# Idle work for TensorE, kept rows, four probability banks and new instruction orders in a graph-attention kernel

## Chip, cores and metric

The kernel runs on the eight cores of one Trainium2 chip. Each core computes its own share of the rows and no core waits for another. The time is device microseconds of the slowest core, the median over executions.

## What is computed

`x` is 4096x256, `adj` is 4096x4096, both float32. With `h` the rectified layer norm of `x` and 32 graphs of 64 nodes in the first 2048 rows:

```python
mask = graph_id[:, None] == graph_id[None, :]
query = x @ Wq.T + bq
key = x @ Wk.T + bk
value = x @ Wv.T + bv
a = jnp.where(mask, query @ key.T * scale, 0.0)
scores = (a + b + edge_encoding) * jnp.where(mask, 1.0, -1000000.0)
softmax = jax.nn.softmax(scores, axis=-1) * mask
return softmax @ value
```

Here `x` is `h`, and `b` and `edge_encoding` are both `adj`. Rows behind the last pointer (2048 to 4095) all fall into one graph. The result is added to the input `x`.

## The kernel before

A core owns 512 rows in four tiles of 128: tiles 0 and 1 ("big") lie in the last graph of 2048 nodes, tiles 2 and 3 ("small") in graphs of 64. For a big tile the mask holds over 2048 columns, which come in four chunks of 512; for a small tile it holds in a block on the diagonal. The other 2048 or more columns ("outside") count only for the maximum and the sum of the softmax.

The stages are these. SyncE issues all loads in the order in which its queue is written (line 325 on): the first two key tiles, the weights `prep_sb`, the other key tiles, then the adjacency rows. VectorE takes the statistics of a group of key tiles, GpSimd raises to the power -1/2 (`root`, line 379), and ScalarE and GpSimd normalise and rectify (`normalise`). TensorE projects the weights into `G` (line 1031), turns the rows (`turn`, line 1063), makes queries from them (`queries`), and forms the scores of the big tiles chunk by chunk (`scores_high`, `scores_low`, lines 1082 and 1087). To keep float32 accuracy with the faster rounded format, turned rows and queries are split in a high part, rounded by ScalarE (`round_turned`, `take_query`), and a low part, the rest, by VectorE or GpSimd (`split_turned`, line 729; `split_query`, line 736).

VectorE reduces each chunk while it adds the adjacency rows (`score`, line 747); `in_min` is read out behind it. It takes the minima of the outside columns (`min_off`, line 759). When both chunk minima and outside minima are known, ScalarE takes the exponentials with sums (`exp_big`, line 557; `exp_off`, line 565; `exp_small`). TensorE turns the probabilities in eight pairs of key tiles (`turn_probs`, line 1118) into two banks, `turn_bank[1]`; VectorE and ScalarE copy them out (`take_probs`, `split_probs`); TensorE multiplies them with the rows (`attend`, line 1138). Pairs 5, 6 and 7 run in split form, three products for one. At the end stand the value rows (`value_rows`, line 1165), the division of the sums (`weigh`, `divide`, lines 787 to 826), the bias, the residual and four stores (line 353).

Each engine runs its list of instructions in the order in which the code calls these helpers; the semaphores say what each waits for. There is no scheduler. In the parts of an engine's program the order is thus written out by hand, and the change is mostly in these lists. `WARM = 8` products of `ident` (line 1026) stand ahead of everything on TensorE.

## Time and profile before

| | us |
|---|---|
| median of 3 runs | 65.83 (65.0 to 65.98) |
| the profiled execution | 65.33 |
| its span, core 0 | 63.5 |
| spans of its cores 0 to 7 | 63.5, 62.8, 60.9, 63.5, 60.2, 63.1, 63.3, 62.4 |

The span runs from the first to the last instruction of a core; the execution's time also holds what lies around it (1.83 us here). Timelines name an engine, the line of kernel.py and the operation, and merge neighbours of one kind ("x8"). A matrix product in float32 is two passes, so counts of TensorE in the trace are twice those of the program. In brackets stands how long the engine was idle and what released it. The page is of core 0; the queries for other cores are of the same execution.

### The profile page before, as it was taken

The page shows a single profiled execution, that of the slowest core. Times are in us where ns is not written, and L with a number is a line of the kernel's source. Part 1 is how long each engine was busy: PE and PEld are TensorE (multiplying, and loading weights), DVE is VectorE, ACT ScalarE, POOL GpSimd, SP SyncE. Part 2 cuts the span into 40 slices and gives each one's busy share as a digit, 9 for nine tenths or more (in the row PEclk, how much of TensorE's full clock was granted, in tenths as well). Part 3 has the DMA queues.
Part 4 walks back from the last instruction along what each step waited for, and adds up shares of the span by engine and source line. Part 5 has one row for each costly group of instructions (what it writes and reads, how often), then busy time and mean ns, then how long its engine had stood idle before and what let it go on. Part 6 is the DMA issues. An engine that isn't in the chain of part 4 may idle for free.

```text
span 63.5 us, 991 instructions; the slowest of 8 cores (60.2 to 63.5 us)
## 1 busy us (share of the span) xinstructions
PE 51.6 (81%) x278; PEld 44.0 (69%) x278; DVE 46.7 (74%) x148; ACT 40.4 (64%) x80; POOL 33.4 (53%) x58
## 2 busy tenths in 40 slices
PE   0996999998999999709998799999999999970000
PEld 0994779985867888307886688989899999840000
DVE  4734079699999990599768998899999988794000
ACT  0043606999297949920699999979999999220000
POOL 5004116689898995960009399997980005904000
PEclk9999999999999999999999999999999999999555
DMA  0798999999999999999999997100000000004320
GB/s 0 178 281 155 355 237 338 392 307 226 320 374 320 337 366 289 339 314 337 351 361 346 351 304 279 72 10 10 0 0 0 0 0 0 10 0 151 104 96 5
DMA packets 3692, 12.57 MB, mean 198 GB/s; under 512 B 354, under 2 KB 866, under 8 KB 2914
## 3 DMA queue, kind: packets, MB, share of 16 engines
q1 hardware_dynamic: 3680, 12.46, 61.6%
q8 instruction: 4, 0.07, 0.4%
q14 instruction: 6, 0.05, 0.4%
q10 hardware_dynamic: 2, 0.00, 0.0%
HBM read 11.93 MB, written 0.52 MB: 196 GB/s over the span
## 4 chain that ended last, share of the span: by engine, by line
DMA 40%; SPq 20%; DVE 15%; issue 5%; POOL 5%; ACT 4%; POOLq 0%; DVEq 0%
DMA adj_sb<-adj 40%; DVE adj_sb L759 11%; SPq L345 6%; SPq L332 5%; SPq L328 3%; ACT adj_sb L565 3%; SPq L349 2%; POOL xo L427 2%; SPq L346 2%; POOL out_sb L423 1%; SPq L340 1%; POOL out_sb L433 1%; DVE PT_lo L862 1%; DVE PT_hi L857 1%; ACT prep_sb L647 1%
## 5 line engine op out<-in xcount | busy, mean ns | idle before, releaser
L759 DVE TENSOR_SCALAR_CACHE_REDUCE adj_sb<-adj_sb 128x1024 f32<-128x1024 f32 (+1 forms) x8 | 14.0, 1746 | 2.8 <-DMA adj_sb<-adj 2.8
L565 ACT ACTIVATE adj_sb<-adj_sb,off_bound 128x1024 f32<-128x1024 f32 (+1 forms) x8 | 12.6, 1575 | 0.3 <-DVE off_bound L765 0.3
L1138 PE MATMUL turn_bank<-PT,xk 128*128 128x256 f32 x40 | 9.7, 384 | 0.6 <-DVE PT L857 0.6
L379 POOL TENSOR_TENSOR rstd<-var_eps,half 128x2 f32<-128x2 f32 (+1 forms) x6 | 5.2, 873 | 7.5 <-DVE minus_mean L717 7.5
L703 DVE BATCH_NORM_STATS2 moments<-xk 128x6 f32<-128x256 f32 x16 | 5.7, 412 | 4.2 <-DMA xk<-x_keys 4.2
L1138 PEld LDWEIGHTS turn_bank<-PT,xk 128*128 128x128 f32 x40 | 7.2, 190 | 1.7 <-DVE PT L857 0.8
L518 ACT ACTIVATE xk<-xk,shift,rstd 128x256 f32<-128x256 f32 x11 | 6.2, 601 | 2.9 <-POOL shift L383 2.9
L1082 PE MATMUL score_bank<-hT_hi,Q_hi 128*128 128x512 f32 x16 | 5.3, 421 | 2.3 <-DVE in_min L747 2.0
L747 DVE CUSTOM_DVE_ANT_0 adj_sb<-score_bank,adj_sb 128x512 f32<-128x512 f32 x8 | 5.4, 685 | 0.9 <-PE score_bank L1087 0.9
L1082 PEld LDWEIGHTS score_bank<-hT_hi,Q_hi 128*128 128x128 f32 x16 | 2.6, 189 | 3.8 <-DVE in_min L747 2.9
L557 ACT ACTIVATE adj_sb<-adj_sb,bound 128x512 f32<-128x512 f32 (+1 forms) x6 | 5.2, 862 | 0.0
L1087 PE MATMUL score_bank<-hT_hi,Q_lo 128*128 128x512 f32 x16 | 5.1, 403 | 0.0
L1026 PE MATMUL query_bank<-ident 128*128 128x128 f32 x16 | 3.8, 431 | 1.7 <-POOL ident L363 1.7
L533 ACT CAST hT_hi<-turn_bank 128x512 fp32r<-128x512 f32 (+1 forms) x10 | 4.5, 499 | 1.0 <-PE turn_bank L1063 1.0
L1087 PE MATMUL score_bank<-hT_lo,Q_hi 128*128 128x512 f32 x16 | 5.0, 391 | 0.0
L1063 PE MATMUL turn_bank<-ident,xk 128*128 128x128 f32 x32 | 4.8, 293 | 0.0
L1063 PEld LDWEIGHTS turn_bank<-ident,xk 128*128 128x128 f32 x32 | 4.1, 152 | 1.0 <-ACT xk L518 0.3
L525 ACT COPY hT<-turn_bank 128x256 f32<-128x256 f32 (+1 forms) x6 | 2.5, 450 | 3.6 <-PE turn_bank L1063 3.6
L1118 PE MATMUL turn_bank<-ident,adj_sb 128*128 128x128 f32 x32 | 4.7, 273 | 0.0
L1026 PEld LDWEIGHTS query_bank<-ident 128*128 128x128 f32 x16 | 3.5, 330 | 1.7 <-POOL ident L363 1.7
L1118 PEld LDWEIGHTS turn_bank<-ident,adj_sb 128*128 128x128 f32 x32 | 3.9, 141 | 0.7
L1031 PE MATMUL score_bank<-prep_sb 128*128 128x256 f32 x8 | 3.8, 654 | 0.6 <-DMA prep_sb<-prep 0.6
(115 smaller groups left out, 120.0 us busy)
## 6 DMA issues: line engine op xcount, KB each, us to landing
adj_sb<-adj SPq DMA_DIRECT2D x6, 1024.0 KB, 21.4
adj_sb<-adj SPq DMA_DIRECT2D x4, 512.0 KB, 14.1
xk<-x_keys SPq DMA_DIRECT2D x3, 512.0 KB, 9.5
prep_sb<-prep SPq DMA_DIRECT2D x1, 514.0 KB, 4.8
xk<-x_keys SPq DMA_DIRECT2D x2, 256.0 KB, 4.8
xo<-x_own SPq DMA_DIRECT2D x1, 512.0 KB, 13.4
out<-out_sb SPq DMA_DIRECT2D x4, 128.0 KB, 3.1
wv_sb<-wv_t SPq DMA_DIRECT2D x1, 384.0 KB, 19.1
```

The source lines that it names most:

```text
L379: pool.tensor_tensor(rstd[:, s], var_eps[:, s], half[:, 0:1].broadcast_to([P, len(t)]), ALU.pow).then_inc(rstd_ready, 1)
L518: act.activation(h_tile(t), x_tile(t), ACT.Relu, bias=shift[:, t:t + 1], scale=rstd[:, t:t + 1]).then_inc(h_ready, 1)
L565: act.activation(s, s, ACT.Exp, bias=off_bound[:, t:t + 1], scale=-OFF_SCALE, accum_out=sums[:, t, n:n + 1]).then_inc(off_summed[t], 1)
L703: last = dve.bn_stats(moments[:, i, :], x_tile(i))
L747: dve.tensor_tensor_reduce(a, score_bank[t][:], a, -2.0, BIG, ALU.add, ALU.min, in_min[:, t, c:c + 1]).then_inc(scored[t], 1)
L759: dve.tensor_scalar(a, a, 1.0, None, ALU.mult, ALU.min, accum_out=off_min[:, i, k:k + 1]).then_inc(off_done[i], 1)
L1026: pe.matmul(query_bank[:, 0:P], ident[:], ident[:], start=True, stop=True)
L1063: last = pe.transpose(turn_bank[g % 2][i][:, cols(k)], h_tile(t)[:, cols(i)], ident[:])
L1082: pe.matmul(bank, Q_hi[:, j, q], hT_hi[:, j, keys], start=(j == 0), stop=False)
L1087: last = pe.matmul(bank, a[:, j, q], b[:, j, keys], start=False, stop=(b is hT_lo and j == KD - 1))
L1118: last = pe.transpose(prob_bank[p % 2][:, cols(k * BT + t)], adj_sb[:, t, cols(2 * p + k)], ident[:])
L1138: last = pe.matmul(acc_bank[i][:, 0:BW], a[:, k, cols(i)], b[:, k * BW:(k + 1) * BW], start=(p == 0 and k == 0), stop=(p == PAIRS - 1 and ...
```

## The change

Six things change together.

1. TensorE multiplies a cleared tile `calm` instead of `ident`: 7 products from VectorE's first clear on, 3 after the first rows, 2 after the means, 2 after the root and 1 after the shift. The projection is in two halves, the first turn between them.
2. Loads: the own big rows are no longer loaded twice. `h_own` holds their normalised form, and `xk` keeps the rows for the residual. The weights `wv_sb` come last, the blocks on the diagonal of the small tiles by themselves (`diag`).
3. Probabilities are turned into four banks (`turn_bank[1]` and `score_bank`), pairs in a new order, and a tile or half of the accumulator at a time. The pairs in split form stay 5, 6 and 7; rounding their rows goes from ScalarE to GpSimd (`round_rows`).
4. Semaphores of turned rows, queries and `G` are kept for each half. Tiles normalised by GpSimd are turned before they are rectified: `evacuate` and `split_turned` rectify as they copy.
5. Weights and division of the big tiles (`weigh`, `divide_big`) and their bias go to GpSimd; both small tiles finish on VectorE. Small queries are copied by VectorE. Each big tile's outside exponential is one instruction.
6. Stores: tile 1 from ScalarE's queue, tiles 2, 3, 0 from SyncE's. The orders of all engines are written anew.

TensorE, start of the program. The rows are line, operation, destination<-inputs, shape and count; banks carry their number. Before:

```order
L1026 MATMUL query_bank<-ident 128x128 x8
L1031 MATMUL score_bank0<-prep_sb 128x256 x4
L1063 MATMUL turn_bank00<-ident,xk 128x128 x2
L1063 MATMUL turn_bank01<-ident,xk 128x128 x2
L1040 MATMUL small_bank<-prep_sb 128x1 x4
L1076 MATMUL query_bank<-hT_32,G 128x256 x4
```

After:

```order
L1180 MATMUL query_bank<-calm 128x128 x7
L1180 MATMUL query_bank<-calm 128x128 x8
L1186 MATMUL score_bank0<-prep_sb 128x256 x2
L1245 MATMUL turn_bank00<-ident,h_own 128x128 x2
L1245 MATMUL turn_bank01<-ident,h_own 128x128 x2
L1186 MATMUL score_bank1<-prep_sb 128x256 x2
L1196 MATMUL turn_bank11<-prep_sb 128x1 x4
L1275 MATMUL query_bank<-hT_32,G 128x256 x2
L1275 MATMUL small_bank<-hT_32,G 128x256 x2
```

Eight more products stand ahead of the first half of the projection (`score_bank0`), and the second half stands behind the first turn.

VectorE around the last score reductions (`ISA` with `in_min`; `off_min` is an outside minimum of tile 0 of 1024 columns). Before:

```order
L759 TENSOR_SCALAR adj_sb,off_min<-adj_sb 128x1024
L729 TENSOR_TENSOR hT_lo<-turn_bank01,hT_hi 128x512
L747 ISA adj_sb,in_min<-score_bank0,adj_sb 128x512
L747 ISA in_min 128x1
L747 ISA adj_sb,in_min<-score_bank1,adj_sb 128x512
L747 ISA in_min 128x1
L759 TENSOR_SCALAR adj_sb,off_min<-adj_sb 128x1024
L765 TENSOR_SCALAR off_bound<-off_min 128x1
L747 ISA adj_sb,in_min<-score_bank0,adj_sb 128x512
```

After:

```order
L883 ISA adj_sb,in_min<-score_bank0,adj_sb 128x512
L883 ISA in_min 128x1
L860 SCALAR_TENSOR_TENSOR hT_lo<-turn_bank01,hT_hi 128x512
L883 ISA adj_sb,in_min<-score_bank1,adj_sb 128x512
L883 ISA in_min 128x1
L895 TENSOR_SCALAR adj_sb,off_min<-adj_sb 128x1024 x2
L883 ISA adj_sb,in_min<-score_bank0,adj_sb 128x512
L883 ISA in_min 128x1
L901 TENSOR_SCALAR off_bound<-off_min 128x1
L883 ISA adj_sb,in_min<-score_bank1,adj_sb 128x512
L883 ISA in_min 128x1
L906 TENSOR_REDUCE bound<-in_min 128x1
L875 TENSOR_SCALAR Q_small<-query_bank,c_col 128x256
```

Both outside minima stand behind the reduction (2,1), and the bound of tile 0 behind the last reduction.

VectorE at the end, from the copies of the attended rows on. Before:

```order
L916 COPY AT_big<-turn_bank01 128x256
L834 SCALAR_TENSOR_TENSOR out_sb<-wv_sb,in_raw,small_bank 128x256
L809 TENSOR_REDUCE off_raw<-sums 128x2
L813 TENSOR_TENSOR in_sum<-in_raw,factor 128x2
L815 TENSOR_TENSOR off_sum<-off_raw,factor 128x2
L818 TENSOR_TENSOR total<-in_sum,off_sum 128x2
L821 RECIPROCAL recip<-total 128x2
L823 TENSOR_TENSOR scale<-factor,recip 128x2
L834 SCALAR_TENSOR_TENSOR out_sb<-wv_sb,in_raw,query_bank 128x256
L842 SCALAR_TENSOR_TENSOR out_sb<-out_sb,scale,xo 128x256
L851 SCALAR_TENSOR_TENSOR out_sb<-score_bank0,scale,xo 128x256
L851 SCALAR_TENSOR_TENSOR out_sb<-score_bank1,scale,xo 128x256
```

After, from the sum of the small tiles on:

```order
L923 TENSOR_REDUCE in_raw<-sums 128x2
L994 TENSOR_TENSOR PT_lo<-score_bank1,PT_hi 128x512
L931 TENSOR_TENSOR in_sum<-in_raw,factor 128x2
L944 SCALAR_TENSOR_TENSOR off_sum<-sums,factor,in_sum 128x1 x2
L984 COPY AT_big<-turn_bank00 128x256
L984 COPY AT_big<-turn_bank01 128x256
L952 SCALAR_TENSOR_TENSOR h_small<-query_bank,factor,h_small 128x256
L944 SCALAR_TENSOR_TENSOR total<-sums,factor,off_sum 128x1 x2
L960 RECIPROCAL recip<-total 128x2
L952 SCALAR_TENSOR_TENSOR h_small<-small_bank,factor,h_small 128x256
L968 SCALAR_TENSOR_TENSOR out_sb<-h_small,recip,xo 128x256 x2
L977 SCALAR_TENSOR_TENSOR out_sb<-turn_bank11,scale,xo 128x256
L977 SCALAR_TENSOR_TENSOR out_sb<-turn_bank10,scale,xo 128x256
L829 UNCONDITIONAL_BRANCH
L1077 CAST g_ptr<-g_ptr_id 128x33
```

and beside it GpSimd, from the third rounding on:

```order
L457 CAST h_hi<-xk 128x512
L459 TENSOR_TENSOR h_lo<-xk,h_hi 128x512
L505 TENSOR_TENSOR off_z<-off_bound,u 128x2
L508 TENSOR_SCALAR row_z<-off_z,bound 128x1 x2
L512 TENSOR_TENSOR lag<-row_z,bound 128x2
L512 TENSOR_TENSOR lag<-row_z,off_z 128x2
L542 TENSOR_SCALAR xo<-wv_sb,in_part 128x256
L545 TENSOR_TENSOR xo<-xo,xk 128x256
L553 TENSOR_SCALAR h_small<-wv_sb,in_sum 128x256 x2
L542 TENSOR_SCALAR xo<-wv_sb,in_part 128x256
L545 TENSOR_TENSOR xo<-xo,xk 128x256
```

The tiny sums of the big tiles have left VectorE, and row-wide bias sums stand beside its last instructions.

The core of the diff:

```diff
-    SPLIT = PAIRS - 3
-    SPLIT_TILE = 2 * SPLIT
-    WARM = 8
+    SPLIT = (5, 6, 7)
+    CALM = 7
 
     EXPS = (slice(0, CH), slice(CH, 2 * CH), slice(2 * CH, H))
+    EXP_OF = (0, 0, 1, 1, 2, 2, 2, 2)
...
-        prob_bank = turn_bank[1]
+        prob_bank = [*turn_bank[1], *score_bank]
...
+            h_own = sb("h_own", [P, BT, D], to=regular)
...
+        def residual(i):
+
+            return xk[:, i, :] if i < BT else xo[:, i, :]
...
+            load_prep()
+            load_x(1)
+            load_x(2)
+            load_x(3)
...
+            load_x(4)
...
+            load_own()
...
+            load_off(0)
+            load_diag(0)
+            load_off(1)
+            load_diag(1)
+            load_small(0, 0)
+            load_small(0, 1)
+            load_small(1, 0)
+            load_small(1, 1)
+            load_values()
+            store(2)
+            store(3)
+            store(0)
             sp.wait_ge(stored, OT * 16)
...
+                def round_rows(p):
...
+                    pool.wait_ge(rows_split[n], 1)
+                    pool.tensor_tensor(h_lo[:, 2 * n:2 * n + 2, :], rows, h_hi[:, 2 * n:2 * n + 2, :].bitcast(F32),
+                                       ALU.subtract).then_inc(rows_split[n], 1)
+
+                def rectify(g):
...
+                def weigh(i):
...
+                    pool.tensor_tensor(off_z[:, s], off_bound[:, s], u[:, s], ALU.add).then_inc(weigh_step[i], 1)
...
+                    for t in range(i * BT, (i + 1) * BT):
+                        pool.tensor_scalar(row_z[:, t:t + 1], off_z[:, t:t + 1], bound[:, t:t + 1], None, ALU.min
+                                           ).then_inc(weigh_step[i], 1)
...
+                    for n, part in enumerate((bound, off_z)):
+                        pool.tensor_tensor(lag[:, n, s], row_z[:, s], part[:, s], ALU.subtract
+                                           ).then_inc(weigh_step[i], 1)
...
+                def divide_big():
...
+                    pool.tensor_tensor(in_sum[:, s], in_raw[:, s], factor[:, 0, s], ALU.mult
...
+                    pool.tensor_tensor(off_sum[:, s], sums[:, s, len(EXPS)], factor[:, 1, s], ALU.mult
...
+                    pool.tensor_tensor(total[:, s], in_sum[:, s], off_sum[:, s], ALU.add
...
+                    pool.tensor_tensor(recip[:, s], total[:, s], minus_one[:, 0:1].broadcast_to([P, BT]), ALU.pow
...
+                    pool.tensor_tensor(scale[:, s], factor[:, 0, s], recip[:, s], ALU.mult
...
+                    pool.tensor_tensor(in_part[:, s], in_sum[:, s], recip[:, s], ALU.mult
...
+                def add_bias(i):
...
+                    pool.wait_ge(sum_step[0], 7)
+                    pool.tensor_scalar(xo[:, i, :], bv_bc, in_part[:, i:i + 1], 0.0, ALU.mult, ALU.add
+                                       ).then_inc(biased[i], 1)
+                    pool.wait_ge(biased[i], 1)
+                    pool.tensor_tensor(xo[:, i, :], xo[:, i, :], residual(i), ALU.add).then_inc(biased[i], 1)
...
+                def weigh_bias(t):
...
+                    pool.tensor_scalar(h_small[:, t, :], bv_bc, in_sum[:, BT + t:BT + t + 1], 0.0, ALU.mult, ALU.add
+                                       ).then_inc(weighed_bias[t], 1)
...
+                round_rows(5)
...
+                weigh(0)
+                round_rows(6)
+                divide_big()
+                round_rows(7)
+                weigh(1)
+                add_bias(1)
+                weigh_bias(0)
+                weigh_bias(1)
+                add_bias(0)
...
+                def evacuate(to, bank, g, done):
+
+                    if NORM_ON_POOL[g]:
+                        act.activation(to, bank, ACT.Relu).then_inc(done, 1)
+                    else:
+                        act.copy(to, bank).then_inc(done, 1)
...
+                def factors(i):
+
+                    act.wait_ge(weigh_step[i], 3 + BT)
+                    s = slice(i * BT, (i + 1) * BT)
+                    act.activation(factor[:, :, s], lag[:, :, s], ACT.Exp).then_inc(factor_ready[i], 1)
...
+                factors(0)
...
+                factors(1)
                 exp_off(3, 1)
...
+                store(1)
...
+                    dve.scalar_tensor_tensor(out=hT_lo[:, i, s], in0=bank, scalar=0.0,
+                                             in1=hT_hi[:, i, s].bitcast(F32), op0=ALU.max,
+                                             op1=ALU.subtract).then_inc(hT_lo_ready[g][i], 1)
...
-            for _ in range(WARM):
-                pe.matmul(query_bank[:, 0:P], ident[:], ident[:], start=True, stop=True)
...
+            def run_calm(n):
+
+                for _ in range(n):
+                    pe.matmul(query_bank[:, 0:P], calm[:], calm[:], start=True, stop=True)
...
+            def project(i):
...
-                                     prep_sb[:, o, W_Q + i * P:W_Q + (i + 1) * P],
+                    last = pe.matmul(score_bank[i][:, 0:D], prep_sb[:, o, W_Q + i * P:W_Q + (i + 1) * P],
                                      prep_sb[:, o, W_K:W_K + D], start=(o == 0), stop=(o == KD - 1))
...
+                last.then_inc(G_psum[i], 1)
+
+            run_calm(CALM)
...
+                calm_after_x(3)
+                calm_after_mean(2)
+                calm_after_root(2)
+                calm_after_shift(1)
+                project(0)
                 turn(0)
+                project(1)
                 fold_bias()
```

## Rows read from the trace of the kernel before

**Rows 1.** All cores: us of the span, mean granted TensorE clock.
```profile
core 0: 63.5 us, clock 0.963
...
core 3: 63.5 us, clock 0.967
core 4: 60.2 us, clock 0.993
```

**Rows 2.** TensorE's timeline, core 0: start us, us, engine, line, operation, out<-in, count.
```profile
1.68 3.78 PE L1026 MATMUL query_bank<-ident 128*128 128x128 f32 x16 [1.68 <-POOL ident L363]
6.03 3.78 PE L1031 MATMUL score_bank<-prep_sb 128*128 128x256 f32 x8 [0.57 <-DMA prep_sb<-prep]
9.60 1.06 PE L1063 MATMUL turn_bank<-ident,xk 128*128 128x128 f32 x4
...
28.63 0.73 PE L1082 MATMUL score_bank<-hT_hi,Q_hi 128*128 128x512 f32 x2 [2.04 <-DVE in_min L747]
```

**Rows 3.** TensorE's timeline, core 4, the projection.
```profile
6.21 2.00 PE L1031 MATMUL score_bank<-prep_sb 128*128 128x256 f32 x8 [1.04 <-DMA prep_sb<-prep]
```

**Rows 4.** VectorE's timeline, core 0, first outside minimum.
```profile
26.14 1.22 DVE L759 TENSOR_SCALAR_CACHE_REDUCE adj_sb<-adj_sb 128x1024 f32<-128x1024 f32 x1 [2.31 <-DMA adj_sb<-adj]
```

**Rows 5.** VectorE's timeline, core 3, from the second landing to S.
```profile
10.99 0.75 DVE L703 BATCH_NORM_STATS2 moments<-xk 128x6 f32<-128x256 f32 x2 [5.49 <-DMA xk<-x_keys]
...
20.84 0.69 DVE L747 CUSTOM_DVE_ANT_0 adj_sb<-score_bank,adj_sb 128x512 f32<-128x512 f32 x1 [0.20 <-PE score_bank L1087]
...
32.95 0.69 DVE L747 CUSTOM_DVE_ANT_0 adj_sb<-score_bank,adj_sb 128x512 f32<-128x512 f32 x1 [0.47 <-PE score_bank L1087]
33.56 0.08 DVE L747 DVE_READ_ACCUMULATOR2_ANT in_min<- 128x1 f32 x1
```

**Rows 6.** TensorE's timeline, core 3, from the second queries on.
```profile
32.63 1.89 PE L1076 MATMUL query_bank<-hT,G 128*128 128x256 f32 x8
...
36.02 1.99 PE L1138 MATMUL turn_bank<-PT,xk 128*128 128x256 f32 x8 [0.56 <-DVE PT L857]
...
55.42 1.89 PE L1165 MATMUL score_bank<-wv_sb,AT_big 128*128 128x256 f32 x8
```

**Rows 7.** VectorE's timeline, core 3, plain and three-operand splits.
```profile
16.37 0.74 DVE L729 TENSOR_TENSOR hT_lo<-turn_bank,hT_hi 128x256 fp32r<-128x256 f32 x2
17.11 0.88 DVE L736 SCALAR_TENSOR_TENSOR Q_lo<-query_bank,c_col,Q_hi 128x256 fp32r<-128x256 f32 x2
```

**Rows 8.** Costliest groups, core 0: busy us, mean ns, idle before.
```profile
L759 DVE TENSOR_SCALAR_CACHE_REDUCE adj_sb<-adj_sb 128x1024 f32<-128x1024 f32 (+1 forms) x8 | 14.0, 1746 | 2.8 <-DMA adj_sb<-adj 2.8
...
L557 ACT ACTIVATE adj_sb<-adj_sb,bound 128x512 f32<-128x512 f32 (+1 forms) x6 | 5.2, 862 | 0.0
```

**Rows 9.** ScalarE's timeline, core 3, the last exponential.
```profile
52.52 1.99 ACT L565 ACTIVATE adj_sb<-adj_sb,off_bound 128x2048 f32<-128x2048 f32 x1
```

**Rows 10.** VectorE's timeline, core 3, the end.
```profile
52.72 0.15 DVE L815 TENSOR_TENSOR off_sum<-off_raw,factor 128x2 f32<-128x2 f32 x1
...
55.49 0.70 DVE L815 TENSOR_TENSOR off_sum<-off_raw,factor 128x2 f32<-128x2 f32 x1
...
57.52 0.87 DVE L851 SCALAR_TENSOR_TENSOR out_sb<-score_bank,scale,xo 128x256 f32<-128x256 f32 x2
```

**Rows 11.** GpSimd's timeline, core 3, from the small rows on.
```profile
33.34 0.46 POOL L410 TENSOR_TENSOR diag<-adj_sb,keep_in 128x128 f32<-128x128 f32 x1 [2.42 <-DMA adj_sb<-adj]
...
38.19 1.28 POOL L452 TENSOR_TENSOR out_sb<-xk,w_bc 128x512 f32<-128x512 f32 x1
...
45.08 0.20 POOL L463 TENSOR_TENSOR u<-out_sb,w_bc 128x4 f32<-128x4 f32 x1
45.22 2.52 POOL L402 TENSOR_TENSOR h_lo<-xk,h_hi 128x512 fp32r<-128x512 f32 x2
...
54.75 1.42 POOL L427 TENSOR_TENSOR xo<-xo,out_sb 128x256 f32<-128x256 f32 x2
```

**Rows 12.** SyncE's timeline, core 3, the stores.
```profile
57.63 3.15 SPq L353 DMA_DIRECT2D out<-out_sb  x4
```

1051 lines of the change are left out of this document (590 added, 461 removed).

## The prediction

> **What bounds the kernel now.** I read the spans of all cores first, since the time is that of the slowest. The eight spans fall into kinds: core 4 needs 60.2 us, cores 0 and 3 both 63.5 [rows 1]. A profile of core 0 alone would mislead here, so I asked for the timelines of the other cores too.
>
> On core 0 TensorE is what lags. Its eight warm-up products (16 passes) end at 5.46, and the projection of the weights, eight passes, takes 3.78 us from 6.03 to 9.81, so that the first turn starts only at 9.60, though its rows were ready before 8 [rows 2]. On core 4 the same eight passes take 2.00 us [rows 3]. The one is TensorE's 1.2 GHz, the other its 2.4 GHz; before both, the engine had run 3.5 to 3.8 us of warm-up and waited for the weights. So whether the clock is up when the weights land differs between cores: a full-speed projection ends 1.8 us sooner. Later core 0 has a second hole: VectorE waits 2.31 us for the first adjacency rows outside the block, with a split and two score reductions queued behind it [rows 4], and TensorE waits 2.04 us for them [rows 2]. Core 4 has neither hole, and is 3.3 us shorter.
>
> Core 3 has the same span from another cause. Its second group of rows lands 5.49 us after VectorE asked, at 10.99 [rows 5]. From there VectorE works almost without a break: first score reduction at 20.84, last at 32.95. I call the moment where the last one's minimum is read out S: here 33.56, 22.57 us after the landing. In it are only 0.20 and twice 0.47 us of idle time (one of the two rows is shown) [rows 5]. The clock of the projection is of no weight on this core. Cores 1, 5 and 7 have the like row, between 9.9 and 10.7.
>
> After S TensorE is the full engine: from the second queries at 32.63 to the end of the last value rows at 57.31 it has one gap of 0.56 us [rows 6]. VectorE and ScalarE are close behind.
>
> **The change part by part,** on core 3, since I expect the slowest core afterwards to be one with a late second group.
>
> *Idle work on TensorE.* 7 products from the first clear on, 8 more in portions as x, means, root and shift arrive. At 16 passes in 3.78 us [rows 2] a product costs 0.47 us slow, half of that fast. All 15 slow are 7.1 us, from about 0.9 to 8.0, about where the first h is ready; so even then they displace little, and the clock should be up. Worth up to 1.8 us on cores 0 and 6 and part of it on 1; 0 on core 3. Only half of the projection now stands before the first turn, another 0.9 us at full speed for cores of the first kind. Bounds on the slowest core: 0 to -1.8; I take 0.
>
> *The hole for adjacency rows.* Both minima of tile 0 now come after the score reduction (2,1), and the own rows come as 256 KB less. Where the rows are late, 2.0 us of TensorE go [rows 2, 4]. On core 3 they are not late: 0.
>
> *VectorE from the landing to S.* Same statistics, same eight reductions, same two minima. The three idles, 1.14 us, can go; as the scores still need splits which need ScalarE, I leave 0.3: -0.84. One small minimum moves behind S: -0.13. The eight splits of turned rows become three-operand instructions that also rectify. Nearest rows: a pair of plain ones 0.74, a pair of three-operand ones 0.88 us [rows 7], so 0.07 each at 256 columns, four of the eight being twice as wide: +0.56 to +0.84, or 0 if the width hides it. I take +0.5. Sum -0.45, S at about 33.1. Bounds: -0.97 if the splits cost nothing, +0.7 if no idle goes.
>
> *The ScalarE work between.* The rounding of rows for split pairs leaves ScalarE for GpSimd (three casts); half-turn semaphores let each half start alone. On the path of VectorE they only guard the 0.84 above. If that cover fails, PE and VectorE wait on ScalarE's longer run (normalise 3 before the second half of round 2), at most two normalisations, 1.1 us.
>
> *After S, ScalarE.* The exponentials of the block are the same six, 5.2 us; those outside, four halves and four whole ones before, are now six whole ones at 2.0 [rows 8, 9]. The minimum for tile 0's bound is now taken behind the last score reduction instead of ahead of it, so they start at S+0.15. The last two need the minimum of tile 3. VectorE does before it: six of the eight minima, all but two narrow ones (14.0 less 2.4 [rows 8], some 11.3 as they follow one another), two query copies (0.8), five copies out of the banks and one split at about 0.6 (3.6), the small scores and bounds (1.4): S+17.1. ScalarE has done its other work by then and waits. Then 2.0, the factors 0.15, 2.0: the last exponential ends at S+21.4. Before it ended at 54.51, S+20.95 [rows 9].
>
> *After S, TensorE.* Same products in a new order, four banks of turned probabilities where there were two. The gap of 0.56 can go: last value rows at S+23.2 (before S+23.75).
>
> *VectorE's end.* Behind the last exponential: two sums, a reciprocal, one row sum of 0.45, two small finishes and two large ones, 0.4 to 0.48 each [rows 10]: S+21.4+2.95 = S+24.35. Before, VectorE ended at 58.39, S+24.83. The chain for the large tiles (weights, division, 11 tiny instructions) is now GpSimd's.
>
> *GpSimd against VectorE.* The same sum of two columns takes 0.15 us at 52.72 and 0.70 at 55.49, where it ends as GpSimd's row sums end [rows 10, 11]. The new end puts five such VectorE instructions and two finishes beside six row-wide GpSimd ones. One such meeting costs 0.55 us; I count one, +0.5, with bounds 0 and 3 (1.65). The end is then S+24.85, no gain.
>
> The Trainium skill (SBUF — State Buffer, "Who interferes with whom") says that VectorE and GpSimd share a pair of ports as an exclusive lock, held for a whole instruction. The row of 0.70 agrees, and by that rule the meetings add up rather than overlap, which speaks for the upper bound and against this change.
>
> *The stores.* Four stores leave one queue, 3.15 us of issue from 57.63, so 0.79 each, and the last is issued at 60.78; the span ends 2.72 later [rows 1, 12]. Now the two small ones are ready 1.7 us before VectorE's end, ScalarE's queue takes the third, and the last is issued at 0.1 to 0.9 behind VectorE's end: S+24.85+0.9+2.72 = S+28.45, before S+29.94. That is -1.5; bounds 0 and -1.6 (two whole issues).
>
> The Trainium skill (DMA: Bandwidth & Descriptors, "Issuing engines are not separate DMA queues") calls the issue time saved by a second engine usually small beside the transfer. By that the split would be worth nothing and the sum 0.8 less; the row has 0.79 us of issue with nothing beside it.
>
> *Sum.* 33.1 + 28.45 = 61.55 against 63.5: -1.95. The profiled execution took 65.33 with 1.83 around its span; its own forecast is 63.4. The median of the three runs is 65.83, 0.5 above it, and with it I predict 63.9, 3% less.
>
> **The rivals.** *A, the large gain.* The waits of cores 0 and 6 were the rule and the late landing the exception in this one execution. Core 0: S at 32.87 would lose the hole (2.0) and nearly 1 in front, with the -1.5 behind it: -4.3, 61.5 us. Against it: four of eight cores had the landing at 10 or later.
>
> *B, no change.* The orders fit too tightly: the 0.3 that I left is all of the 1.14, and three meetings with GpSimd (+1.1 more) fall in the end: -1.95+0.84+1.1 = 0, 65.8; with half of that 64.9. For it: VectorE has more to do than before (a sixth copy, two query copies, a fourth finish of a bank or row, less eleven tiny sums: +0.6 in all), and it had few gaps.
>
> *C, slower: GpSimd becomes the bound.* Its line after the landing of the small rows at 33.34: masks 0.9, shift rows 7.0 (38.19 to 45.22), masks, weights, then each round of rows a cast and a difference of 1.26 [rows 11], the division, the next round, weights again. With casts at 1.1 the third round ends at S+18.0, and the seventh pair needs it at S+19.3. It decides from 1.3 us of excess; each further us is one us of time, as factors, the last exponential and the small finishes hang on it too. Casts at twice the difference (2.5) and 0.5 for each of 16 tiny instructions make 2.8+4.8 = 7.6 of excess, less 1.3, or +6.3: 70.2. At half of that excess, 66.4. Against it: tiny ones take 0.2 there, and a wider one of 128 columns 0.46 [rows 11].
>
> *D, the clock does not come up.* If idle work leaves the clock low at the weights, cores 0 and 6 start their turn near 9.9 as before. But their hole for adjacency rows goes as well, and they end near core 3: 63.9 still. So a failure there hardly moves the sum.
>
> **How the numbers follow.** Forecast 0.44 and D 0.05 at 63.9, A 0.14 at 61.5, B 0.28 at 65 to 65.8, C 0.09 at 66.4 to 70. A measurement of this kernel tells about 2% from no change: 64.5 and 67.15 are the lines. Of the forecast and D some five sixths lie below 64.5, of B nothing: with A 0.55 faster, 0.38 within, 0.07 slower. The range takes in most of A and of B: 61.8 to 66.3.
>
> **What would show it.** Right: projection passes at 0.25 us on all cores; no wait of VectorE for adjacency rows before the last scores; S about 22 us after the second group lands; the last exponential at S+21.4; stores on two queues, the last issued within 1 us of VectorE's end. Wrong: a small sum of 0.6 us or more several times at the end (B); TensorE waiting for GpSimd's split rows before pairs 6 or 7 (C); slowest core with an early landing (A).

## The result, and the profile after

The changed kernel takes 62.67 us (median of 10 runs, 62.16 to 64.04), the kernel before 65.93 on the same chip (10 runs, 65.0 to 67.21). The ratio is 0.957 with an interval of 0.951 to 0.963: 4.3% faster. Some executions are disturbed (the cores of one die show a lower clock), and they are left out of the ratios but not of the medians of the experiments.

The time was forecast at 63.9, and 62.67 lies inside the range. How it came about differs from the forecast in several terms.

The spans of all cores of the changed kernel, as [rows 1] for before:

```profile
core 0: 59.2 us, clock 0.995
...
core 3: 60.7 us, clock 0.959
...
core 6: 57.9 us, clock 1.000
core 7: 60.8 us, clock 0.958
```

Two cores are slowest, 3 and 7, and again they are those with a late second group. The profiled execution took 62.6 us around a span of 60.8.

VectorE of core 7, as [rows 4, 5] and [rows 7, 10] for before (start, duration, and in brackets at the end the idle time ahead of it and what ended it):

```profile
10.31 0.75 DVE L833 BATCH_NORM_STATS2 moments<-xk 128x6 f32<-128x256 f32 x2 [4.67 <-DMA xk<-x_keys]
...
16.66 0.74 DVE L860 SCALAR_TENSOR_TENSOR hT_lo<-turn_bank,hT_hi 128x256 fp32r<-128x256 f32 x2
...
20.50 0.69 DVE L883 CUSTOM_DVE_ANT_0 adj_sb<-score_bank,adj_sb 128x512 f32<-128x512 f32 x1 [1.38 <-PE score_bank L1300]
...
33.06 0.08 DVE L883 DVE_READ_ACCUMULATOR2_ANT in_min<- 128x1 f32 x1
...
52.70 0.87 DVE L944 SCALAR_TENSOR_TENSOR off_sum<-sums,factor,in_sum 128x1 f32<-128x1 f32 x2
...
54.88 0.84 DVE L944 SCALAR_TENSOR_TENSOR total<-sums,factor,off_sum 128x1 f32<-128x1 f32 x2
...
57.02 0.87 DVE L977 SCALAR_TENSOR_TENSOR out_sb<-turn_bank,scale,xo 128x256 f32<-128x256 f32 x2
```

Read off: the landing at 10.31, S at 33.06 (22.75 later), VectorE's end at 57.02 + 0.87 = 57.89, which is S+24.83. A pair of three-operand splits takes 0.74, as the pair of plain ones did [rows 7]. No wait for adjacency rows is left on any core. The wait for the first scores is 1.38 us, where it was 0.20.

TensorE of core 7, as [rows 2, 3, 6] for before, then one row of core 0, then the granted clock of core 7 by the microsecond (window, its length, busy time and passes, clock, DMA share, GB/s):

```profile
6.50 0.94 PE L1180 MATMUL query_bank<-calm 128*128 128x128 f32 x6 [0.37 <-POOL rstd L434]
7.27 1.03 PE L1186 MATMUL score_bank<-prep_sb 128*128 128x256 f32 x4
8.14 0.60 PE L1245 MATMUL turn_bank<-ident,h_own 128*128 128x128 f32 x4
...
13.85 0.66 PE L1245 MATMUL turn_bank<-ident,xk 128*128 128x128 f32 x4 [1.62 <-ACT xk L639]
15.03 2.04 PE L1289 MATMUL score_bank<-hT_hi,Q_hi 128*128 128x512 f32 x4 [0.53 <-ACT hT_hi L647]
```

```profile
14.21 1.16 PE L1289 MATMUL score_bank<-hT_hi,Q_hi 128*128 128x512 f32 x4 [0.53 <-ACT hT_hi L647]
```

```profile
14.00:15.00 1.00, 0.50 (x4) 0.87 0.96 268
15.00:16.00 1.00, 0.97 (x2) 0.50 1.01 344
16.00:17.00 1.00, 1.00 (x4) 0.50 1.02 397
17.00:18.00 1.00, 1.00 (x4) 0.50 1.06 383
18.00:19.00 1.00, 1.00 (x8) 0.93 0.97 344
```

The weights' projection runs at full rate (1.03 us for four passes) and the first turn starts at 8.14, where core 0 of before started at 9.60 [rows 2]. But behind two gaps of 1.62 and 0.53 us the granted clock goes to 0.50, the lower of the two levels (1.2 GHz), for some three microseconds: four score passes take 2.04 us, where the same passes take 1.16 on core 0. Only cores 3 and 7 show the 1.38 us wait, and they are the slowest.

The stores, as [rows 12] for before:

```profile
56.74 1.52 SPq L380 DMA_DIRECT2D out<-out_sb  x3
```

```profile
57.53 0.39 ACTq L722 DMA_DIRECT2D out<-out_sb  x1
```

From VectorE's end at 57.89 to the end of the span are 2.91 us; on core 3 of before it was 63.5 - 58.39 = 5.11.

So the books of the slowest core, core 3 of before against core 7 of after: landing -0.68, landing to S +0.18, S to VectorE's end 0.00, tail -2.20; together -2.70, which is 63.5 to 60.8. The first of these I take for chance: late landings lie between 9.9 and 11.1 us in the executions of both kernels and their variants. Landing to S looks as if nothing had happened there. It is a gain of 1.2 us and a loss of 1.4, as the experiments show.

### The profile page after: what moved, and what is told of

The parts are those of the page before. It is cut to its first block, busy times and chain, and to the rows that moved or that the text cites. A ratio compares the mean times of both kernels' runs of the same rounds, so it can differ in the third digit from the quotient of the medians.

```text
span 60.8 us, 1089 instructions; the slowest of 8 cores (57.9 to 60.8 us)
## 1 busy us (share of the span) xinstructions
PE 52.6 (86%) x292; PEld 44.7 (74%) x292; DVE 47.1 (77%) x142; ACT 36.5 (60%) x69; POOL 39.3 (65%) x80
## 4 chain that ended last, share of the span: by engine, by line
PE 57%; DMA 14%; DVE 12%; issue 4%; ACT 4%; POOL 2%; SPq 1%; DVEq 0%; ACTq 0%
PE turn_bank L1341 21%; DMA xk<-x_keys 14%; PE score_bank L1289 6%; PE turn_bank L1245 4%; PE score_bank L1295 4%; PE score_bank L1300 4%; PE turn_bank L1318 4%; DVE adj_sb L883 3%; DVE adj_sb L895 3%; PE score_bank L1318 3%; PE turn_bank L1379 3%; PE query_bank L1204 2%; PE small_bank L1353 2%; PE small_bank L1372 1%; DVE out_sb L977 1%
## 5 line engine op out<-in xcount | busy, mean ns | idle before, releaser
L685 ACT ACTIVATE adj_sb<-adj_sb,off_bound 128x2048 f32<-128x2048 f32 x6 | 12.0, 2000 | 0.6 <-DVE off_bound L901 0.6
L1341 PE MATMUL turn_bank<-PT,xk 128*128 128x256 f32 x32 | 7.7, 379 | 0.0
L1180 PE MATMUL query_bank<-calm 128*128 128x128 f32 x30 | 5.9, 358 | 1.5 <-DVE calm L814 1.1
L1180 PEld LDWEIGHTS query_bank<-calm 128*128 128x128 f32 x30 | 5.1, 256 | 2.2 <-DVE calm L814 1.0
L645 ACT ACTIVATE hT_hi<-turn_bank 128x512 fp32r<-128x512 f32 x6 | 3.4, 592 | 4.6 <-PE turn_bank L1245 4.6
L1341 PEld LDWEIGHTS turn_bank<-PT,xk 128*128 128x128 f32 x32 | 5.7, 190 | 0.6
L469 POOL TENSOR_SCALAR xk<-xk 128x512 f32<-128x512 f32 (+1 forms) x3 | 3.9, 1291 | 0.8 <-PE turn_bank L1245 0.8
L860 DVE SCALAR_TENSOR_TENSOR hT_lo<-turn_bank,hT_hi 128x256 fp32r<-128x256 f32 (+1 forms) x8 | 4.2, 544 | 0.0
L568 POOL TENSOR_TENSOR out_sb<-out_sb 128x512 f32<-128x512 f32 (+7 forms) x8 | 3.7, 460 | 0.6
L459 POOL TENSOR_TENSOR h_lo<-xk,h_hi 128x512 fp32r<-128x512 f32 x3 | 3.9, 1289 | 0.2
```

The lines of the kernel that those rows point to most:

```text
L685: act.activation(s, s, ACT.Exp, bias=off_bound[:, t:t + 1], scale=-OFF_SCALE, accum_out=sums[:, t, n:n + 1]).then_inc(off_summed[t], 1)
L1180: pe.matmul(query_bank[:, 0:P], calm[:], calm[:], start=True, stop=True)
L1341: last = pe.matmul(acc_bank[i][:, 0:BW], rows[k][:, cols(i)], probs[:, k * BW:(k + 1) * BW], start=(p == 0 and k == 0 and probs is terms[0 ...
```

## The experiments

Twelve runs followed. For each kernel I read three stretches on every core: landing of the second group to S, S to VectorE's end, and the tail from there to the end of the span.

### Idle products in the gap

```diff
                 query(0, 0)
                 query(0, 1)
+                calm_before_turn(4)
                 turn(1)
```

> The changed kernel with four more idle products (eight passes, 0.94 us at full clock) between the first queries and the second turn, into a bank that the turn then overwrites. Theory 1 (the clock fall of late cores is on the path): in the changed kernel the two slowest cores, whose second group landed at 10.3, had TensorE idle 1.62 us before the second turn and 0.53 us behind it, then a granted clock of 0.5 for about 3 us; four score passes took 2.04 us instead of 1.16 and the weights' spread 1.66 instead of 1.03. VectorE waited 1.38 us for the first scores only on these cores. With the gap at 0.7 us the clock stays at 1.0 on them, the wait falls to 0.5 or less, and the time falls by 0.6 to 1.0 us (ratio to the kernel before 0.943 to 0.948 instead of 0.957). Theory 2 (the fall is hidden, as the late splits of the turned rows would have held the low products anyway): clock up, but the time within 0.3 us of the changed kernel. Rival: the added passes delay the early cores' second turn by 0.9 us, these become the slowest, and the time stays or rises by up to 0.4 us.

Measured: 63.27 us, ratio 0.965 (0.956 to 0.973). Core 3, with its landing at 10.79, still fell to the lower level and needed 22.96 us from landing to S; core 7, landing at 10.78, kept its clock and needed 21.33. So the price of a fall is 1.4 to 1.6 us from landing to S, more than the 0.6 to 1.0 that theory 1 put on the time. But four products do not exclude it, and the time did not get less. Core 7, which kept its clock, ended at 61.5 like core 3, as its stores took 4.55 us behind VectorE's end against 2.91.

Over all runs of the changed front without added idle products, leaving out cores whose first rows were late too, seven cores had the second group at 10.0 or later. Three of them fell (22.75, 22.75 and 22.80 us from landing to S), four did not (21.36, 21.36, 21.37 and 21.37). Core 4 of the control run kept its clock behind a longer gap than core 7 had above:

```profile
14.52 0.66 PE L1245 MATMUL turn_bank<-ident,xk 128*128 128x128 f32 x4 [2.11 <-ACT xk L639]
15.70 1.17 PE L1289 MATMUL score_bank<-hT_hi,Q_hi 128*128 128x512 f32 x4 [0.53 <-ACT hT_hi L647]
```

The length of the gap alone does not decide it. With added products one late core of six fell. That is fewer, but six cores do not prove it. What decides between a fall and none stays open.

### All four stores on one queue

```diff
             store(3)
+            store(1)
             store(0)
...
-                store(1)
```

> The changed kernel with all four stores on SyncE's queue again (order 2, 3, 1, 0). In the kernel before, core 3 spent 5.1 us from VectorE's last instruction to the end of the span, in the changed kernel 2.9; one of the four issues had taken 1.8 us before, the longest of the changed kernel 0.56. Theory 1 (the prediction's: four issues on one queue add up, the second queue takes one off): the fourth issue starts 0.4 to 0.8 us later, the long issue of 1.5 to 2.2 us is back, and the time rises by 0.8 to 2.0 us (ratio 0.969 to 0.987). Theory 2 (the new order of the finishes did it, two small ones 1.7 us ahead of the end, not the queue): no issue over 0.8 us, the last store is issued at most 0.4 us later, and the time rises by 0 to 0.4 us (ratio 0.957 to 0.963).

Measured: 63.18 us, ratio 0.963 (0.955 to 0.971), some 0.4 us more than the changed kernel by the ratios, with intervals that overlap. Neither theory holds as a whole. The last issue came only some 0.3 us later (58.2 against 57.9 on late cores). But on six of eight cores the tail was 4.5 to 5.6 us, where the changed kernel had that on one of eight. On these six one store landed 4.0 to 4.7 us after its issue; single issues of 1.16 and 1.74 us stand on two of them. The two cores with a short tail, 2.93 and 3.32 us, show what four issues in a row cost by themselves: little. The slowest core happened to be one of the two, so the time hardly shows it.

### No portions of idle work

```diff
-    CALM = 7
+    CALM = 9
...
-                calm_after_x(3)
-                calm_after_mean(2)
-                calm_after_root(2)
-                calm_after_shift(1)
```

> The changed kernel with nine idle products from the first clear on and none in portions (before: seven and eight in portions), so TensorE idles from about 5.3 us to the weights' projection at 7.3 us. The prediction took the idle work for 0 on the slowest core and up to 1.8 us on cores of the first kind. Theory 1 (the prediction): the projection runs at a granted clock of 0.5 on some or all cores, its first half takes about 1.9 us instead of 1.03, and the time rises by 0 to 0.4 us, as the second group of the late cores lands at 10.3 and is waited for anyway. Rival: without the clock up at the weights it stays down longer, first queries and second turn slip by 1 us or more on every core, and the time rises by 1.0 to 2.0 us (ratio 0.972 to 0.987).

Measured: 64.35 us, ratio 0.984 (0.976 to 0.992). The time is the rival's, and the prediction's 0 for the idle work on the slowest core is wrong: without the portions the changed kernel loses 1.7 us (64.35 against 62.67), over half of its gain. TensorE of core 6, the slowest, with its landing at 10.44:

```profile
1.05 4.21 PE L1180 MATMUL query_bank<-calm 128*128 128x128 f32 x18 [1.05 <-DVE calm L814]
7.43 2.04 PE L1186 MATMUL score_bank<-prep_sb 128*128 128x256 f32 x4 [2.18 <-DMA prep_sb<-prep]
...
13.39 2.05 PE L1275 MATMUL query_bank<-hT,G 128*128 128x256 f32 x4
15.24 1.60 PE L1275 MATMUL small_bank<-hT,G 128*128 128x256 f32 x4
16.68 0.60 PE L1245 MATMUL turn_bank<-ident,xk 128*128 128x128 f32 x4
```

Nearly every pass from 7.43 to the queries takes twice its time, and the second turn starts 6.2 us after the landing; in the changed kernel it is 3.5. The queue up to the queries is long enough that it reaches past the late landing. I had seen on core 3 of before that the projection ended ahead of the landing, and had not followed the queries behind it. It is not so on every core, as the rival had it: cores 3 and 6 need 23.62 and 24.04 us from landing to S, but the late cores 0 and 5 only 21.37 and 21.36, core 5 even with a first half of the projection of 2.05 us, as its second half took 1.12.

### Bias sums on VectorE

```diff
-                add_bias(1)
                 weigh_bias(0)
                 weigh_bias(1)
-                add_bias(0)
...
                 split_probs(7)
+                add_bias(1)
+                add_bias(0)
                 weigh_in_small()
```

> The changed kernel with the two bias-and-residual sums of the large tiles taken from GpSimd (two instructions each, one of them a sum of two rows in 0.74 us) to VectorE (one three-operand instruction each, about 0.45 us), placed where VectorE waits 0.55 us for the last factors. Theory 1 (meetings: VectorE's pairs of one-column sums took 0.87 and 0.84 us and each ended only with GpSimd's row sum): both pairs take 0.3 us, VectorE does 0.9 us more of which 0.55 lies in its wait, and its end comes 0.4 to 0.6 us sooner; ratio 0.947 to 0.951. Rival: the pairs are slow by themselves (a dependence of the second column's on the semaphore, not a lock): they stay at 0.85 us, and VectorE's end comes 0.3 us later, ratio 0.957 to 0.962.

Measured: 62.69 us, with 66.02 for the kernel before beside it, and no ratio, so whether the time fell is not shown. The stretch that it was made for is plain: S to VectorE's end is 24.31 to 24.44 us on all eight cores, against 24.83 to 25.24 in the kernel before and 24.57 to 24.86 in the changed kernel. Core 5, VectorE and GpSimd:

```profile
50.46 0.88 DVE L975 SCALAR_TENSOR_TENSOR xo<-wv_sb,in_part,xk 128x256 f32<-128x256 f32 x2
51.27 0.16 DVE L929 TENSOR_TENSOR in_sum<-in_raw,factor 128x2 f32<-128x2 f32 x1
51.54 0.35 DVE L942 SCALAR_TENSOR_TENSOR off_sum<-sums,factor,in_sum 128x1 f32<-128x1 f32 x2
...
53.58 0.34 DVE L942 SCALAR_TENSOR_TENSOR total<-sums,factor,off_sum 128x1 f32<-128x1 f32 x2
```

```profile
51.59 1.02 POOL L553 TENSOR_SCALAR h_small<-wv_sb,in_sum 128x256 f32<-128x256 f32 x2 [0.59 <-issue]
```

The pairs of one-column sums take 0.35 and 0.34 us, where they took 0.87 and 0.84 beside GpSimd's row sums. The prediction's price of a meeting, 0.55, is about right (0.50 to 0.52). There were two meetings, not one, and only the second lay on the path to the end: its pair starts at S+21.82 here as on core 7 of the changed kernel. Ahead of it, VectorE's 0.88 us more of work went into its wait of 0.55 us and into the time that the shorter first pair set free. The rule of the Trainium skill (SBUF — State Buffer, "Who interferes with whom"), an exclusive lock on a shared pair of ports, agrees with the pairs that stood beside GpSimd's sums of two rows. GpSimd's product of one row, begun 0.05 us after the first pair here, did not lengthen that pair (0.35 us on seven of eight cores, 0.54 on one).

### Single edits put into the kernel before

The store of tile 1 on ScalarE's queue:

```diff
-            for t in (*range(BT, OT - 1), *range(BT), OT - 1):
+            for t in (*range(BT, OT - 1), 0, OT - 1):
...
                 scale_rows(OT - 1)
+                act.wait_ge(out_ready[1], 1)
+                act.dma_start(out[1], out_sb[:, 1, :]).then_inc(stored, 16)
```

> The kernel before with one edit of the change alone: the store of tile 1, the last to be finished, leaves ScalarE's queue; SyncE keeps the other three. Theory 1 (the prediction's: what counts is how many issues stand on the queue): from VectorE's last instruction to the end of the span 4.0 to 5.7 us on the eight cores of before fall by 0.8 or more, to 3.2 to 4.6; time 0.8 to 1.6 us less (ratio 0.976 to 0.988). Theory 2 (in the run of the changed kernel with one queue the last issue came at most 0.25 us later, so the queue is of little weight; what counts is that two stores are ready earlier): the tail falls by at most 0.4 us, as three of four stores still become ready within 0.8 us; ratio 0.993 to 1.003.

Measured: 65.29 us, ratio 0.998 (0.993 to 1.003). Theory 2: the tail is 4.2 to 5.7 us, where it was 4.0 to 5.7. The rule of the Trainium skill that I had weighed and set aside (DMA: Bandwidth & Descriptors, "Issuing engines are not separate DMA queues": the time saved is usually small) agrees with this run, and my price of 0.79 us for an issue taken off the queue does not. That price was a mean over unlike issues: of the four on core 3 of before the longest took 1.81 us and the median was 0.43.

The front edits:

```diff
-            for _ in range(WARM):
+            for _ in range(7):
...
+            pe.wait_ge(x_in[0], 16)
+            for _ in range(6):
...
-                min_off(0, 0)
                 split_turned(4)
                 score(2, 0)
                 score(2, 1)
+                min_off(0, 0)
```

(In this run the idle products multiply a cleared tile, from the first clear on.)

> The kernel before with the front edits alone: 13 idle products, seven from the first clear on and six behind the first rows, where it had eight; and the first minimum outside the block behind the score reductions of the third chunk. Theory 1 (the prediction: cores 0 and 6 lose their waits, a core with a late second group keeps 22.6 us from landing to the last read-out): projection at full clock on all cores, no wait of 2 us for adjacency rows, early-landing cores at 60 to 61 us of span, the late ones at 63 to 63.5; time 0 to 0.5 us less (ratio 0.992 to 1.0). Rival (the changed kernel without its portions was 1.7 us slower, its late cores too, so idle work reaches the late cores): they end 0.7 us or more sooner and the time falls by 0.7 to 1.7 us (ratio 0.974 to 0.989).

Measured: 65.7 us, ratio 1.005 (1.001 to 1.010), no gain at all. The projection ran at full rate on seven of eight cores, and of the waits for adjacency rows only short ones were left, 0.3 to 1.1 us on three cores, all behind S. But all four late cores needed 23.2 to 23.3 us from landing to S, against 22.6 before. Core 3 shows what the moved minimum had covered, a wait for ScalarE:

```profile
27.78 0.69 DVE L732 TENSOR_TENSOR hT_lo<-turn_bank,hT_hi 128x512 fp32r<-128x512 f32 x1 [1.17 <-ACT hT_hi L535]
```

So an edit that I had put at 0 on core 3 costs 0.6 us there, as long as ScalarE's order is the old one.

Both together:

> The kernel before with both, the front edits and the store of tile 1 on ScalarE's queue. If the two add up to what they do alone, the ratio is the product of their ratios, within its interval. Theory 1 (the gain of 4.3% comes for the most part from these few lines): ratio 0.960 to 0.972. Theory 2 (it comes from the new orders, the four banks and the divided half-steps between landing and the end): ratio 0.985 to 1.0.

Measured: 65.4 us, ratio 0.998 (0.991 to 1.005). The product of the two single ratios is 1.003, inside the interval. Theory 2: the few lines alone give nothing.

The whole end of the changed kernel's stores:

```diff
-            for t in (*range(BT, OT - 1), *range(BT), OT - 1):
+            for t in (*range(BT, OT), 0):
...
-                add_rows(OT - 1)
...
-                scale_rows(OT - 1)
+                act.wait_ge(out_ready[1], 1)
+                act.dma_start(out[1], out_sb[:, 1, :]).then_inc(stored, 16)
...
                 finish_small(2)
+                finish_small(3)
```

> The kernel before with the changed kernel's end of the stores: the last small tile finished by one VectorE instruction behind the other small one (before: a scaling on ScalarE and a row sum on GpSimd, the last work of all), SyncE storing 2, 3 and 0, ScalarE tile 1. With the second queue alone (run before) the tail behind VectorE's end stayed at 4.2 to 5.7 us on all cores, one issue of 1.4 to 1.9 us on half of them. Theory 1 (the late row sum of GpSimd is what holds the last store back): VectorE's end 0.4 us later, the tail at 2.8 to 3.5 us on most cores, no issue over 0.8 us, the time 0.9 to 1.6 us less than before (ratio 0.976 to 0.987). Theory 2 (something else in the kernel before, such as the later and tighter finishes, makes the issue long): tail still over 4 us on most cores, ratio 0.995 to 1.01.

Measured: 65.17 us, ratio 0.996 (0.989 to 1.003), theory 2 by the time. VectorE's end is S+25.2 to S+25.4, 0.4 later as expected, and the tail 3.6 to 4.7 us. On the mean of the cores it fell by 0.7 us against the run with the second queue alone (4.6 to 4.0), so GpSimd's late row sum is a part of it, but it is still longer than the 2.8 to 3.5 of the changed kernel, and more than half of what it fell is paid back on VectorE.

### One step of ScalarE's old order

```diff
                 normalise(1, 1)
+                normalise(2, 0)
                 take_query(0)
                 take_query(1)
                 round_turned(1, 0)
                 round_turned(1, 1)
-                normalise(2, 0)
                 normalise(2, 1)
```

> The changed kernel with one step of ScalarE's old order: the first normalisation of the third group ahead of the query copies and of the second group's rounding, instead of behind them. In the kernel before ScalarE waited there for the third group's shift, and the first score products started 6.7 us after the second group's landing on every late core; in the changed kernel 4.7. Theory 1 (this order is where the time between landing and the last read-out went): first scores 1.5 to 2.2 us later, 6.2 to 6.9 us after the landing, landing to last read-out 22.3 to 22.9 on late cores with the clock up (21.36 in the changed kernel), time up by 0.8 to 1.5 us (ratio 0.969 to 0.980). Theory 2 (VectorE's own work sets that stretch, as the prediction had it, and the divided splits give the gain): landing to last read-out within 0.4 us of 21.36, ratio 0.954 to 0.963.

Measured: 66.98 us, ratio 1.028 (1.013 to 1.042), beside 0.966 (0.952 to 0.981) for the changed kernel. One instruction moved by four places costs the whole gain. That this makes it slower than the kernel before is less firm: its eight executions took 65.25 to 67.83 us, those of the kernel before 64.53 to 67.77. Theory 1 had the place right and the price too low. Core 5, landing at 10.58; ScalarE, TensorE and VectorE in turn:

```profile
15.70 0.60 ACT L639 ACTIVATE xk<-xk,shift,rstd 128x256 f32<-128x256 f32 x1 [1.63 <-POOL shift L438]
16.21 0.46 ACT L670 ACTIVATE Q_hi<-query_bank,c_col 128x256 fp32r<-128x256 f32 x1
```

```profile
17.55 1.74 PE L1289 MATMUL score_bank<-hT_hi,Q_hi 128*128 128x512 f32 x4 [2.76 <-ACT hT_hi L647]
19.09 1.92 PE L1204 MATMUL query_bank<-prep_sb,bk_wide 128*128 128x257 f32 x4
```

```profile
23.18 0.69 DVE L883 CUSTOM_DVE_ANT_0 adj_sb<-score_bank,adj_sb 128x512 f32<-128x512 f32 x1 [2.81 <-PE score_bank L1300]
```

The first scores on core 3 of before, which landed at 10.99:

```profile
17.71 1.17 PE L1082 MATMUL score_bank<-hT_hi,Q_hi 128*128 128x512 f32 x4 [1.65 <-ACT hT_hi L533]
```

ScalarE waits 1.63 us for the third group's shift with the second group's rounding queued behind it. The first scores start 7.0 us after the landing (6.7 in the kernel before, 4.7 in the changed one). Then TensorE, 2.76 us idle, comes back at the lower level (spread weights 1.92 us instead of 1.03), and VectorE waits 2.81. Landing to S is 24.9 to 25.2 us on the three late cores with timely first rows, 3.5 to 3.8 above the 21.37 of the control: some 2.3 for the order (7.0 less 4.7), the rest about what a fall of the clock costs. This shows that the new order is needed for the gain. It does not show that it is enough, as it was not put into the kernel before alone.

### The changed kernel again, and two combinations

> The changed kernel itself, as a measure for the others of this call. Expected: ratio 0.950 to 0.963 as in its first measurement; late cores at 21.4 us from landing to last read-out where the clock stays up and 22.8 where it falls; 24.83 from there to VectorE's end; tails of 2.8 to 3.5 us, and 4.5 us on one to three of eight cores.

Measured: 63.23 us, ratio 0.966 (0.952 to 0.981), a little above what was expected. The late cores need 21.37 us to S, tails are 2.7 to 3.7 us and once 4.5. In the profiled execution the slowest core was none of the late ones but core 1 (62.2 us of span). TensorE and ScalarE there:

```profile
1.05 3.36 PE L1180 MATMUL query_bank<-calm 128*128 128x128 f32 x14 [1.05 <-DVE calm L814]
6.49 3.75 PE L1180 MATMUL query_bank<-calm 128*128 128x128 f32 x16 [2.08 <-DMA xk<-x_keys]
10.03 1.91 PE L1186 MATMUL score_bank<-prep_sb 128*128 128x256 f32 x4
```

```profile
8.80 1.09 ACT L639 ACTIVATE h_own<-xk,shift,rstd 128x256 f32<-128x256 f32 x2 [3.35 <-POOL shift L438]
```

Here the first rows came two microseconds late. The eight products that stand behind them then run at half rate, 3.75 us, and with half of the projection behind them the first turn starts at 11.73, though its rows were ready at 9.9. On such a core the idle work holds up the real one. Late first rows and a first turn at 10.2 to 11.3 stand on the slowest core of three of the other profiled executions of this front.

> The changed kernel with both sums of bias and residual on VectorE, as in the run before with that edit alone, and eight idle products (1.88 us) instead of none ahead of the second turn. With four, one of two cores whose rows landed at 10.8 still fell to a granted clock of 0.5 and needed 22.96 us from landing to the last read-out, the other kept its clock and needed 21.33. Theory 1 (the clock fall is 1.4 us of the slowest core): no core falls, late cores take 21.3 to 21.5 from landing to the last read-out and 24.3 from there to VectorE's end, the early cores pay 1.2 us and stay below the late ones; ratio 0.925 to 0.942. Rival: the early cores, held up by 1.9 us of idle products, become the slowest, or the ends of the stores (4.5 us instead of 2.9 on some cores of every run) decide: ratio 0.945 to 0.955.

Measured: 63.17 us, ratio 0.958 (0.948 to 0.968), nearer to the rival. No core fell at the first scores, the one late core needed 21.43; but three cores had late first rows (4.9 to 6.0 against 4.33), and on the slowest of them (62.9) the eight added products came on top of the eight portions.

> The changed kernel with both sums of bias and residual on VectorE and four idle products ahead of the second turn. The first alone took VectorE's end from 24.83 to 24.33 after the last read-out; the second kept the clock up on one late core of two. Theory 1 (both are on the path of the slowest core): ratio to the kernel before lower than that of the changed kernel in this call by 0.008 to 0.020 (0.5 to 1.3 us). Rival (the slowest core is chosen by lateness of landings and by the ends of the stores, so that what is won on one core in eight is lost in the spread, and four products hold up the early cores by 0.9 us): within 0.006 of it.

Measured: 62.73 us, ratio 0.948 (0.935 to 0.960), beside 0.966 for the control. The difference of 0.018 is what theory 1 wants, but the intervals overlap, and the medians differ by 0.5 us only (62.73 and 63.23). Late cores: 21.4 us to S and 24.3 from there, as the two parts promised. The 24.3 for the bias sums on VectorE stands on all cores of three runs, and I take it as shown. That four products keep the clock up is not shown: no late core fell here, but there were two.

## Why the prediction came out as it did

*What bounds the kernel.* Right on the surface: in the profiled execution the slowest cores of the changed kernel are those with a late second group, 22.75 us from landing to S. Incomplete below it: that VectorE "works almost without a break" is so, but its instructions were then counted as a sum of fixed length, in which only the waits could go.

*Landing to S, -0.45 predicted.* This is the step that failed. With the clock up it is -1.2 (22.57 to 21.37), beyond my bound of -0.97; a fall of the clock gives 1.4 back, on both slowest cores of the profiled execution, and +0.18 is left. VectorE from the landing to the first score reduction and from there to S, core 3 of before and then core 3 of the control (window, its length, busy time):

```profile
10.99:20.84 9.85, 9.38 (x42) 0.98 1.01 328
20.84:33.56 12.72, 11.53 (x31) 1.00 1.00 339
```

```profile
10.65:19.36 8.71, 8.61 (x40) 1.00 1.00 311
19.36:32.02 12.66, 11.37 (x34) 1.00 0.97 328
```

The gain lies ahead of the first reduction (9.85 to 8.71 us), and most of it is not the waits that I took off (-0.84): idle time fell by 0.27 us (1.66 to 1.39) and busy time by 0.93 (20.91 to 19.98). Ahead of the first reduction the durations of the single rows add up to nearly the same, 10.2 and 9.9 us, but they cover 9.38 and 8.61 us, since more neighbours overlap. In the control, splits stand between a group's statistics and their aggregation: one starts at 13.26, before the statistics ahead of it end at 13.35. In the kernel before the aggregation that needs the statistics comes next, and starts 0.03 us behind their end. That this is what made the list shorter is my reading of the rows, and no run tried it alone. The earlier scores were needed as well, since no reduction can start without them (4.7 us after the landing against 6.7). The three-operand splits cost almost nothing (0.74 for the pair, and 4.2 us for all eight in the control against 4.1 before), not the 0.5 that I added. The price that I put on ScalarE's order, "at most two normalisations, 1.1 us", was measured at 2.3, and at 3.5 to 3.8 with the fall of the clock that came behind it.

*Idle work, 0 on the slowest core.* Wrong, 1.7 us in the changed kernel. In the kernel before the same idea with the moved minimum gave nothing: on late cores the first scores started 6.7 us after the landing with it and without it. There ScalarE's order set that start, which fits that the value of idle work depends on the order behind it.

*The hole for adjacency rows.* It went on all cores, as said. Its price on a late core, 0.6 us in the old order, was missed.

*S to VectorE's end.* S+24.85 predicted, S+24.83 measured; the last exponential ends at S+21.4 against 21.2 (my terms as listed add up to 21.25), the last value rows at S+23.2 against 23.64. The rows of core 7, ScalarE and TensorE:

```profile
52.26 1.99 ACT L685 ACTIVATE adj_sb<-adj_sb,off_bound 128x2048 f32<-128x2048 f32 x1
54.16 0.18 ACT L685 ACTIVATION_READ_ACCUMULATOR adj_sb<-adj_sb,off_bound 128x1 f32 x1
```

```profile
54.81 1.89 PE L1379 MATMUL turn_bank<-wv_sb,AT_big 128*128 128x256 f32 x8
```

The 0.5 for meetings was the right size, from two meetings instead of one. The experiment without them takes just that off.

*The stores.* -1.5 predicted from fewer issues on the queue, -2.2 measured, and the reason was wrong: the second queue gives nothing in the kernel before. In the changed kernel and its runs with the same stores the tail is short on five to seven of eight cores, against two of eight without the second queue, though the last issue of the late cores starts only 0.3 us sooner. So of the 2.70 us in the books of the slowest core 0.68 is chance and 2.20 the tail, whose cause is shown only in part.

*The rivals.* A, slowest core with an early landing: not in the main execution, though the late first rows of the control are a case that I had not listed. B: the meetings came, but the idles that I feared on VectorE were paid for by the earlier scores. C: GpSimd's casts took 0.61 us, not 1.1, and its third round ended at 49.60 + 1.28 = S+17.8, so it never bound. D did not occur on cores with timely first rows, but its claim that a slow projection "hardly moves the sum" is wrong: the run without portions lost 1.7 us by it. GpSimd's third round on core 7:

```profile
48.91 0.61 POOL L457 CAST h_hi<-xk 128x512 fp32r<-128x512 f32 x1
49.60 1.28 POOL L459 TENSOR_TENSOR h_lo<-xk,h_hi 128x512 fp32r<-128x512 f32 x1
```

So the forecast was near in part by luck. Its span was 61.55, and the measured one 60.8: landing 0.68 sooner by chance, landing to S 0.64 longer (22.75 against 22.11), S to VectorE's end 0.02 and the tail 0.7 shorter (2.91 against 3.62). In landing to S two errors cancel, 0.75 us of gain that I did not see and 1.4 for a fall of the clock that I did not expect. The rest of the miss, some 0.5, is the allowance of the median over the profiled execution, which was 0.1 this time (62.67 and 62.6).

## What to carry over

When an engine looks busy from end to end, its idle time is not all that can go: compare the sum of its rows with the time that they cover, and look which neighbours overlap. An instruction that waits on one engine's queue is priced by everything behind it and by what the wait does to the next engine, here 2.3 us for a normalisation of 0.6, and up to 3.8 with the clock that fell behind it. Idle work must end when the real work is ready also on the core where the data come late, and a part of a change tried alone in the old order can be worth nothing or less. A price per instruction that is a mean of unlike ones (0.79 us for an issue) predicts nothing about taking one away.

## What was not expected of the hardware

- The granted clock in the rows does not tell the whole rate. On core 6 of the run without portions the passes from 7.43 took twice their time (2.04 us for four, 1.03 elsewhere) while the clock of these microseconds reads 1.00; on core 4 of that run, and at the first scores of core 7 above, it reads 0.50. The same holds for core 0 of before, whose projection of 3.78 us from 6.03 the prediction put down to the lower clock:

```profile
7.00:8.00 1.00, 1.00 (x4) 1.00 0.95 387
8.00:9.00 1.00, 1.00 (x4) 1.00 1.17 254
```

  Whether such passes run at the lower level and the record misses it, or are slow for another reason, is not shown. The duration of a known pass is the surer sign.
- The tail has two lengths. In the changed kernel it is 2.8 to 3.5 us on seven cores and 4.55 on the eighth, where one store landed 4.1 us after its issue, while the slowest on the others took 2.4 to 3.1, though no issue took longer there than elsewhere; the runs with four idle products and without portions show the same on three cores each. In the kernel before and its variants single issues take up to 2.4 us. I found no cause: neither the number of queues nor GpSimd's last row sum explains more than a part of it. It stays open, and with it some 0.8 us of the tail: on the mean of the cores it is 4.9 us before, 4.0 with the stores' end changed alone, and 3.2 in the changed kernel.
